# Causal attention: the diagonal corners weighted on VectorE after the exponential, not by a triangle product on TensorE before it

**Profiler page.** How to read it: one execution, slowest core, us unless ns; L and a number is a source line. 1 busy time by engine, 2 the same in 40 slices (tenths; PEclk the granted TensorE clock), 3 DMA queues, 4 the chain that set the end, 5 groups by cost and what they waited for, 6 DMA issues and landing times. The chain is left out here.

```text
span 3525.3 us, 54775 instructions
## 1 busy us (share of the span) xinstructions
PE 3405.6 (97%) x19242; PEld 1378.8 (39%) x19242; DVE 2489.1 (71%) x4059; ACT 2129.8 (60%) x2518; POOL 1637.1 (46%) x799
## 2 busy tenths in 40 slices
PE   6999998999999999999999999988989999899999
PEld 3444443333333333333333333324434444344444
DVE  6777776777777777777777777736664444577775
ACT  3444442577777777777776777665555555566655
POOL 0000000687887887888878878777631111100000
PEclk9999998899999999999999999999999999999999
DMA  5454444232322323323223233118854544565553
GB/s 200 155 174 166 173 161 131 69 89 67 92 75 81 90 63 89 89 67 91 78 78 91 66 90 91 51 56 296 308 206 179 195 190 183 233 273 239 217 214 119
DMA packets 216195, 491.35 MB, mean 139 GB/s; under 512 B 46210, under 2 KB 79618, under 8 KB 189194
## 3 DMA queue, kind: packets, MB, share of 16 engines
q1 hardware_dynamic: 202944, 438.51, 37.1%
q10 hardware_dynamic: 13056, 50.33, 3.8%
HBM read 251.77 MB, written 186.67 MB: 124 GB/s over the span
## 5 line engine op out<-in xcount | busy, mean ns | idle before, releaser
L927 DVE TENSOR_REDUCE p_half_max<-p_scores 128x1 f32<-128x512 f32 x2048 | 1286.6, 684 | 364.1 <-PE p_scores L1053 349.1
L894 POOL TENSOR_TENSOR p_pair_sum<-p_probT 128x1024 f32<-128x1024 f32 x512 | 1205.5, 2363 | 341.0 <-ACT p_probT L1020 340.8
L1020 ACT ACTIVATE p_probT<-p_scoresT 128x1024 f32<-128x1024 f32 x1024 | 1007.4, 1023 | 321.5 <-PE p_scoresT L1075 215.4
L1053 PE MATMUL p_scores<-p_kq 96*128 96x512 f16 x2048 | 700.2, 387 | 10.2 <-DMA p_kq<-p_hi_lo 10.0
L1072 PE MATMUL p_scoresT<-p_kq 106*128 106x512 f16 x2048 | 641.5, 380 | 6.5 <-ACT p_probT L1020 6.4
L1081 PE MATMUL p_acc<-p_probT,p_v 128*32 128x512 f32 x4112 | 506.7, 599 | 0.0
L1053 PEld LDWEIGHTS p_scores<-p_kq 96*128 96x128 f16 x2048 | 190.4, 97 | 583.0 <-DVE p_half_max L927 339.0
L1546 PE MATMUL p_acc<-p_hi,all_win 128*128 128x512 f16 x1024 | 389.9, 381 | 4.2 <-DVE p_lo L1482 4.2
L1546 PE MATMUL p_acc<-p_lo,all_win 128*128 128x512 f16 x1024 | 389.9, 381 | 0.0
L1495 DVE TENSOR_REDUCE p_high<-p_g 128x1 f32<-128x2048 f32 x64 | 146.3, 2286 | 235.8 <-ACT p_g L1529 235.8
L1529 ACT ACTIVATE p_g<-p_acc,p_b_in,p_alpha 128x512 f32<-128x512 f32 x256 | 193.8, 777 | 163.9 <-PE p_acc L1546 163.8
(11 more groups left out here) (197 smaller groups left out, 4256.1 us busy)
## 6 DMA issues: line engine op xcount, KB each, us to landing
h_s<-p_g SPq DMA_DIRECT2D x64, 1024.0 KB, 3.9
p_h<-h_s SPq DMA_DIRECT2D x64, 1024.0 KB, 8.5
p_kq<-p_hi_lo SPq DMA_DIRECT2D x384, 128.0 KB, 2.4
back_raw<-xnT_s SPq DMA_DIRECT2D x17, 1024.0 KB, 6.8
end_recip<-recip_s SPq DMA_DIRECT2D x65, 256.0 KB
p_x<-x SPq DMA_DIRECT2D x16, 1024.0 KB, 6.8
p_ctx<-ctxT SPq DMA_DIRECT2D x16, 1024.0 KB, 6.9
qT_s<-p_qo SPq DMA_DIRECT2D x16, 1024.0 KB, 4.5
```

The source lines that it names most:

```text
L894: pool.tensor_tensor(pair_sum[:, p, j:j + 2, :], probT[:, p % 2, j:j + 2, 0, :], probT[:, p % 2, j:j + 2, 1, :], ALU.add).then_inc(s_pre, 2)
L927: dve.tensor_reduce(half_max[:, par, j * 4 + n // 2, n % 2:n % 2 + 1], scores[:, u % 3, :], axis=AX.X, op=ALU.max, negate=True).then_inc(s ...
L1020: act.activation(probT[:, p % 2, j, :, :], scoresT[:, j % 2, :, :], ACT.Exp).then_inc(s_exp, 1)
L1053: pe.matmul(scores[:, u % 3, :], kq[par][0:QK, 1, j, (blk % 2 * 4 + qt) * P:(blk % 2 * 4 + qt + 1) * P], kq[par][0:QK, 0, j, half * CH:(ha ...
```

**Old kernel.**

| | before |
|---|---|
| median of three runs | 3525.45 us |
| the profiled execution | 3527.11 us, span 3525.3 us |
| instructions | 54775 |
| granted TensorE clock, mean | 0.986 |
| TensorE busy | 3405.6 us (97%) |
| VectorE busy | 2489.1 us (71%) |
| ScalarE busy | 2129.8 us (60%) |
| GpSimd busy | 1637.1 us (46%) |

**Reference program.**

```python
logits = jnp.einsum('bhqd,bhkd->bhqk', qh, kh) / jnp.sqrt(jnp.asarray(PROJ_DIM, jnp.float32))
if use_causal_mask:
    tril = jnp.tril(jnp.ones((S, S), dtype=logits.dtype))
    logits = logits + jnp.log(tril * 1e-09 + 1e-09)
attn = jax.nn.softmax(logits, axis=-1)
out = jnp.einsum('bhqk,bhkd->bhqd', attn, vh)
```

**Patch.** The triangle product is dropped, with its two constants. In its place a constant `tri` of 2 and 1 in f32 (its triangle twice, for two heads) is multiplied into the corners of the exponentials, in SBUF and in place, by two VectorE multiplications of 128 by 256 elements for every pair of heads (`weigh_diagonal`). VectorE does it after the maximum of tile 2 (for heads 2 and 3 of the step before) and of tile 6 (for heads 0 and 1 of this step). GpSimd's additions and the products with the values wait for it, through the semaphore `s_tri`. VectorE's semaphore for the split of the maxima is merged with another.

```diff
-        diag16, tri = m.sb("diag16", [P, P], F16), m.sb("tri", [P, P], F16)
+        tri = m.sb("tri", [P, 2, P])
...
+        triangles = [(blk, p, pair) for blk in range(BLOCKS) for p in range(4) for pair in range(2) if p // 2 == blk % 2]
+        weighted = {key: (t + 1) * 2 for t, key in enumerate(triangles)}
...
                         pool.wait_ge(s_exp, blk * 16 + (p * 4 + j + 4))
+                        if p // 2 == blk % 2:
+                            pool.wait_ge(s_tri, weighted[blk, p, j // 2])
...
+            def weigh_diagonal(blk, p, pair):
+
+                dve.wait_ge(s_exp, blk * 16 + (p * 4 + 2 * pair + 4))
+                for k in range(2):
+                    kt = (2 * p + k) % 4
+                    part = probT[:, p % 2, 2 * pair:2 * pair + 2, k, kt * P:(kt + 1) * P]
+                    dve.tensor_tensor(part, part, tri[:, :, :], ALU.mult).then_inc(s_tri, 1)
...
+                        if n == 2:
+                            was = (blk, p - 1, 1) if p > 0 else (blk - 1, 3, 1)
+                            if was in weighted:
+                                weigh_diagonal(*was)
+                        if n == 6 and (blk, p, 0) in weighted:
+                            weigh_diagonal(blk, p, 0)
...
-                    diagonal = kt // 4 == half
-                    last = pe.matmul(bank, kq[par][:, 0, j, kt * P:(kt + 1) * P], kq[par][:, 1, j, half * CH:(half + 1) * CH],
-                                     start=True, stop=not diagonal)
-                    if diagonal:
-                        last = pe.matmul(bank[:, (kt % 4) * P:(kt % 4 + 1) * P], diag16[:, :], tri[:, :], start=False, stop=True)
+                    last = pe.matmul(scoresT[:, j % 2, k, :], kq[par][:, 0, j, kt * P:(kt + 1) * P], kq[par][:, 1, j, half * CH:(half + 1) * CH],
+                                     start=True, stop=True)
...
+            def diagonal_weighted(blk, p):
+                if (blk, p, 1) in weighted:
+                    pe.wait_ge(s_tri, weighted[blk, p, 1])
...
                             pe.wait_ge(s_exp, blk * 16 + (p * 4 + 2))
+                            diagonal_weighted(blk - (p == 0), last_p)
                             pv(v_par, last_p, 0)
```

**Effect.** Run time went up by 2.2%.

The kernel with the change took 3604.48 us (median of four runs, 3596.7 to 3605.38) against 3526.28 us before in the same comparison: ratio 1.0215, 95% interval 1.0198 to 1.0233. It is 78 us slower. The profiled execution has a span of 3603.6 us with 53431 instructions and a mean granted TensorE clock of 0.983.

The account below looks back on a forecast made before the run. TensorE was taken to bound attention, with VectorE close behind across three score banks. Dropping triangles alone gave 3466 us, but bank order made it about +22 us and a few more: 3550 us, range 3490 to 3620.

Parts of the forecast that it names:

- The triangles would give back at most 59 us: TensorE in attention: 1024 triangle products removed, 0.93 us a block, 3466 us if nothing else moved.
- A pair of multiplications takes 0.75 us: VectorE: one multiplication of 256 elements takes about 0.4 us, a pair 0.75 us, the eight added 3.0 us a block.
- By sums there is room on VectorE, by order there isn't: VectorE about 24.7 us a block against TensorE's 26.1; through three score banks, about +0.35 us a block, +22 us.
- The third stretch: Third stretch between f32 runs when walking the three banks through: claimed 0.35 us shorter; the other two 0.3 and 0.4 longer.
- a clash: VectorE weighting waiting on GpSimd's 2362 ns additions: 1.18 us each, one in three of 256 costing 100 us, 3650 us; one in ten.
- The other side: Reductions catch up during f32 runs, where VectorE idles 1.07 us; half of the 59 us stays, 3495 us; faster 0.25.

Follow-up runs that it names:

- the row sums fetched first: The change, with the fetch of the row sums in odd blocks issued ahead of the loads of the next pair's parts and raw rows: 3679.6 us.
- one multiplication at a time: Against the change: no factor two on the corners; 8 unread multiplications a block, made singly after maxima 2 and 6 of every step: 3653.9 us.

**Why the prediction was right in its direction and a third of the size.**

The prediction said slower, 3550 us (3490 to 3620). Measured were 3604.5 us, 78 us slower and not 24.5. The main cause of the outcome is VectorE's own time: 512 multiplications stand among the maxima that free TensorE's three score banks. A kernel without triangle products, with reductions of the same length in place of the multiplications and read by nobody, took 3560.3 us, against 3482.9 us with neither triangle nor weighting. That is 77.4 us for VectorE's time, more than the 44 us that the dropped triangles give back. The other 44.2 us of the change come only with multiplications for whose result GpSimd and TensorE wait.

The step that failed is that these waits were put at nothing. With only what the prediction had counted, triangles gone and VectorE's time added, the kernel was 34 us slower than before (3560.3 against 3526.4), near the forecast 24.5; the 44.2 us are what the prediction left out.

In the table and below, a period is two blocks, in which the schedule repeats. A stretch is the time from the start of one long run of f32 products (row sums, or products with the values) to the start of the next, and it is weighted when the corners of its step are.

| us in two blocks | shortest period | kernel |
|---|---|---|
| neither triangle nor weighting | 52.72 | 3482.9 |
| triangles alone (before) | 54.11 | 3526.8 |
| reductions as long, unread, spread over all steps | 54.91 | 3550.3 |
| the same at the places of the weightings | 55.20 | 3560.3 |
| the change | 55.92, mean 56.51 | 3604.5 |
| the change and the triangles | 56.56 | 3612.4 |

- The triangles would give back at most 59 us, and TensorE needs some 26.1 us a block without them. The first was too high: with neither, the kernel was 44 us faster, and a block takes 26.36 us. The saving is 1.39 us in two blocks and not 1.86. In the unweighted stretches of before, which have no triangles, the scores already waited about 0.1 us for a maximum, and without triangles all stretches do. Two scores with such a wait between them take 0.69 us there, where two without take 0.60 (timeline of TensorE, the kernel before):

```profile
1519.52 0.60 PE L1053 MATMUL p_scores<-p_kq 96*128 96x512 f16 x2
...
1520.38 0.69 PE L1053 MATMUL p_scores<-p_kq 96*128 96x512 f16 x2
```

- A pair of multiplications takes 0.75 us. That was right: 0.75 us in the timeline.
- By sums there is room on VectorE, by order there isn't. That was right. The stretch from row sums to values was to grow by 0.3 us and grew from 4.92 to 5.27 us; the one from values to row sums by 0.4 us, and grew from 3.93 to 4.39 and from 4.13 to 4.59 us. With the triangles put back beside the weighting the kernel took 3612.4 us, only 8 us more. That is some 20 us of longer periods less some 9 us of the irregular part, so about half of the triangles' time hides there.
- The third stretch, from values to values, was to become 0.35 us shorter, to 4.57 us. This failed. It grew from 4.92 to 5.04 us. I had walked through only the banks, and not the new wait of the values' products for the weights. These are multiplied after maximum 2 of the even step, and end just after TensorE wants them: it stood 0.31 us there. With the unread reductions, which nobody waits for, this stretch is 4.65 or 4.66 us. In two blocks the shortest period is 0.72 us longer for it (55.92 - 55.20), 22 us in 31 periods. The three stretches were to add 0.35 us a block and added 0.9 us.
- GpSimd was to matter only through a clash, at one in ten: a multiplication held up by an addition. That clash stayed small, as GpSimd's additions of weighted pairs start behind the weighting, and the median multiplication took 416 ns. But it was not absent. Once in nearly every block (62 times) a multiplication began some 0.22 us before an addition ended and took 0.50 us and not 0.42. It cost nothing: the second maximum after it needs the score behind the run of values' products, and starts 2.28 us after the start of that run, with or without idle time of VectorE before it. Five took 1.1 to 2.6 us at the end of attention. Where the multiplications were read by nobody and nothing kept them from the additions, 163 of the 512 were held up, and the kernel took 3801.6 us, 241 us more than with the reductions; the prediction had put 100 us on such a clash.
- What the prediction left out is that the same wait makes GpSimd late. Before, its second low part (the subtraction that makes the low halves for a later pair of blocks) started 3.96 us ahead of the row sums beside it (1209.86 and 1213.82), after 2.07 us ahead (1242.98 and 1245.05). The low parts (timelines of GpSimd) and the twelve loads behind them (timelines of the DMA queue), before and after:

```profile
1209.86 2.14 POOL L870 TENSOR_TENSOR p_hi_lo<-p_scaled,p_hi_lo 128x1024 f16<-128x1024 f32 x1
1212.17 8.37 SPq L777 DMA_DIRECT2D p_kq<-p_hi_lo  x12
...
1242.98 2.13 POOL L871 TENSOR_TENSOR p_hi_lo<-p_scaled,p_hi_lo 128x1024 f16<-128x1024 f32 x1
1245.28 7.77 SPq L778 DMA_DIRECT2D p_kq<-p_hi_lo  x12
```

- The loads start 1.9 us later against the row sums' products, the fetch of the row sums stands behind them in the queue and comes late, and VectorE waited 33.0 us for it in 28 reciprocals, where it had waited 2.3 us. A wait of 2.30 us made its period 1.38 us longer, and one of 0.52 us nothing: only what exceeds some 0.91 us costs. That is the irregular part, 18 us; when nobody waited for VectorE's extra work, the wait was 0.9 us in all and the periods were even. The last 3 us are at the end of attention, where the final part took 46.38 us and, with the reductions, 43.33; the five multiplications that were held up are in it. So 22 + 18 + 3 us make up the 44.2 within a microsecond or two.
- The other side was put at 3495 us, with maxima that catch up during the f32 runs. They do not catch up by enough. Even the unread reductions made one at a time, spread over all steps, took the kernel to 3550.3 us, only 10 us less than bunched. So the bunching that the prediction pointed at in odd steps is a small part; the place is the larger one. A single reduction after maximum 2 of an even step or after maximum 6 of an odd one costs nothing (4.65 us from values to values). The other two kinds lie around the row sums, which take one of the three banks themselves, and each costs 0.27 to 0.28 us of its 0.41.

**What to carry to other kernels.**

When work moves from the busiest engine to the second busiest, compare them stretch by stretch between the long runs, and count the banks that lie between: room in the sums is no room where each score waits for a maximum. Then follow every new wait on the moved work to its end: who waits directly, which engine becomes late by waiting, and what that engine starts. A wait that looks like a cost can also be what keeps two engines apart, so take one away only after looking at what it separates.

**What the runs showed of the hardware that I had not expected.**

How hard a VectorE multiplication with two inputs from SBUF is stopped by a GpSimd addition. Multiplications that ran unordered beside the additions took up to 2583 ns for a median of 418, a mean of 762 between 1200 and 1600 us, and the kernel took 3801.6 us; reductions with one SBUF input at the same places took 407 to 421 ns, and the kernel 3560.3 us. The Trainium skill (SBUF — State Buffer, "Who interferes with whom") says that a VectorE instruction with two SBUF inputs contends with a GpSimd instruction that reads SBUF, that `tensor_reduce` never does on trn2, and that the one issued first holds the shared pair for its whole instruction. The stretched multiplications and the even reductions agree with that: each of the 163 that took more than 600 ns ended 0.28 to 0.29 us after the end of an addition. In the pair of 3.13 us the first ended so after the first of two additions, and the second, begun when the second addition was already running, 0.29 us after that one.

A stop can also cost twice. In one period of the change, 60.75 us long, VectorE waited 2.70 us for the row sums, TensorE then stood 1.28 and 0.87 us, and its granted clock fell after that. In the table by windows of that kernel (PE, PEld, DVE, ACT and POOL busy, the granted clock, DMA):

```profile
970.00:976.00 6.00, 3.94 (x24) 1.19 (x24) 3.27 (x8) 2.94 (x4) 2.20 (x2) 0.98 0.27 94
976.00:982.00 6.00, 5.83 (x22) 1.20 (x23) 3.23 (x7) 1.02 (x1) 4.38 (x2) 0.50 0.14 44
```

and in the timeline of TensorE the run of values' products took 3.64 us in place of 1.92:

```profile
974.90 0.39 PE L1072 MATMUL p_scores<-p_kq 96*128 96x512 f16 x1 [1.28 <-DVE p_half_max L930]
976.17 0.61 PE L1072 MATMUL p_scores<-p_kq 96*128 96x512 f16 x1 [0.87 <-DVE p_half_max L930]
...
977.98 3.64 PE L1100 MATMUL p_acc<-p_probT,p_v 128*32 128x512 f32 x16
```

At 0.50 it is the lower of the two levels, 1.2 GHz for 2.4. So a wait of 2.7 us for a late transfer went with a period 4.8 us longer than the undisturbed 55.92; in the periods without such a fall of the clock it would be 1.8 us, the wait less 0.91. Two kernels with more and longer stops have a lower mean clock, 0.96 with the unread multiplications and 0.975 with the row sums fetched first, against 0.983 for the change. It is no rule: with one multiplication at a time TensorE stood 38 times for more than 1.2 us, and the mean clock was 0.986.
